# Splitting and turning the gathered rows for two tiles at once in a recommender tower

**Profile.** The page is one execution under the profiler, slowest core; times in us unless marked ns, Lnnn a source line. Parts: engine busy times, 40 slices in busy tenths (PEclk is TensorE's granted clock), DMA queues, the critical chain, the costliest instruction groups (busy, mean ns, idle before and its releaser), DMA issues.

```text
span 777.1 us, 11504 instructions
## 1 busy us (share of the span) xinstructions
PE 677.1 (87%) x3186; PEld 505.6 (65%) x3186; DVE 601.2 (77%) x1748; ACT 512.8 (66%) x1489; POOL 516.3 (66%) x485
## 2 busy tenths in 40 slices
PE   1688989888888998989898998989898898999998
PEld 1356666666666866666676776666666686667765
DVE  1568988979798487979888758988889758878930
ACT  2458776767677476776768557677767637776732
POOL 6737877778786747868687756877777735555640
PEclk9979999999999999999999999999999999999999
DMA  9200000000000000000000000000000000100000
GB/s 309 79 5 3 4 3 2 3 3 3 4 2 3 3 2 3 3 3 2 3 3 3 3 3 2 4 2 4 3 3 3 3 1 1 68 2 0 2 1 0
DMA packets 8777, 10.70 MB, mean 14 GB/s; under 512 B 3792, under 2 KB 7504, under 8 KB 8457
## 3 DMA queue, kind: packets, MB, share of 16 engines
q1 hardware_dynamic: 3593, 8.65, 3.2%
q0 software_dynamic: 5120, 1.32, 1.8%
HBM read 9.96 MB, written 0.00 MB: 13 GB/s over the span
## 4 chain that ended last, share of the span: by engine, by line
PE 41%; ACT 24%; DVE 22%; issue 6%; POOL 1%; ACTq 0%; POOLq 0%; DVEq 0%
DVE sum_d L554 12%; ACT products L394 10%; PE bank L665 7%; PE bank L667 7%; PE bank L666 7%; DVE z_low L522 5%; PE bank L688 4%; PE bank L680 3%; ACT z L358 3%; ACT z_high L354 3%; PE bank L640 2%; ACT feat L332 2%; PE bank L633 2%; ACT G L332 2%; PE bank L641 2%
## 5 line engine op out<-in xcount | busy, mean ns | idle before, releaser
L554 DVE SCALAR_TENSOR_TENSOR sum_d<-bank,x0T,sum_d 128x128 f32<-128x128 f32 x1280 | 346.2, 339 | 39.8 <-PE bank L667 39.7
L394 ACT ACTIVATE products<-bank,x0T 128x128 f32<-128x128 f32 x768 | 220.2, 373 | 175.3 <-PE bank L667 173.2
L665 PE MATMUL bank<-w_high,x_high 128*128 128x512 f32 (+1 forms) x640 | 275.3, 430 | 9.8 <-DVE sum_d L554 7.0
L667 PE MATMUL bank<-w_high,x_low 128*128 128x512 f32 (+1 forms) x640 | 248.7, 389 | 0.0
L666 PE MATMUL bank<-w_low,x_high 128*128 128x512 f32 (+1 forms) x640 | 248.1, 388 | 0.0
L289 POOL DMA_INDIRECT feat<-in_tables,idx x160 | 170.4, 1065 | 35.0 <-issue 18.7
L298 POOL TENSOR_TENSOR sum_a<-products 128x512 f32<-128x512 f32 x64 | 86.4, 1349 | 150.9 <-ACT products L394 150.8
L665 PEld LDWEIGHTS bank<-w_high,x_high 128*128 128x128 f32 x640 | 121.4, 190 | 42.2 <-DVE sum_d L554 14.6
L666 PEld LDWEIGHTS bank<-w_low,x_high 128*128 128x128 f32 x640 | 121.2, 189 | 24.6
L667 PEld LDWEIGHTS bank<-w_high,x_low 128*128 128x128 f32 x640 | 120.7, 189 | 24.6
L522 DVE TENSOR_TENSOR z_low<-z,z_high 128x512 fp32r<-128x512 f32 x96 | 100.1, 1043 | 29.4 <-ACT z L358 28.7
(11 more groups left out here) (67 smaller groups left out, 627.0 us busy)
## 6 DMA issues: line engine op xcount, KB each, us to landing
feat<-in_tables,idx POOLq DMA_INDIRECT x160, 2.5
G<-in_w SPq DMA_DIRECT2D x1, 2496.0 KB, 9.3
w_sb<-in_w SPq DMA_DIRECT2D x1, 2496.0 KB, 15.7
feat<-in_wt SPq DMA_DIRECT2D x1, 768.0 KB, 5.2
feat<-in_wt SPq DMA_DIRECT2D x1, 512.0 KB, 6.3
G<-in_w0a SPq DMA_DIRECT2D x1, 448.0 KB, 3.6
G<-in_w0b SPq DMA_DIRECT2D x1, 448.0 KB, 4.3
G<-in_selections SPq DMA_DIRECT2D x1, 438.3 KB, 5.0
```

The source lines that it names most:

```text
L394: last = nc.scalar.activation(dst[:, at + i * HID:at + (i + 1) * HID], src[:, i * HID:(i + 1) * HID], ACT.Copy, scale=x0_column(t, c, j))
L554: nc.vector.scalar_tensor_tensor(sum_d[:, n % 2, at], src[:, at], x0_column(t, c, j), so_far, ALU.mult, ALU.add).then_inc(d_done, 1)
L665: mm(dst, x1_high[:, t % 2, at], w1_high[:, cols], start=True, stop=False)
L667: mm(dst, x1_low[:, t % 2, at], w1_high[:, cols], start=False, stop=True).then_inc(p_full, 1)
```

**Old kernel.**

- time, median of 3 runs: 779.43 us (779.08 to 779.72)
- profiled execution: time, span: 778.91 us, 777.1 us
- TensorE (PE) busy: 677.1 us, 87% of the span
- VectorE (DVE) busy: 601.2 us, 77%
- GpSimd (POOL) busy: 516.3 us, 66%
- ScalarE (ACT) busy: 512.8 us, 66%
- PE busy between 220 and 720 us: 447.96 of 500 us
- granted TensorE clock, 40 to 50 us, 50 to 60 us, elsewhere after 60 us: 0.71, 0.77, 1.00

**Reference program.**

```python
def _cin_layer(X0, Xi, W, b):
    H = W.shape[0]
    F0_, Fi = (X0.shape[1], Xi.shape[1])
    Wr = W.reshape(H, F0_, Fi)
    return jnp.einsum('hjk,bjd,bkd->bhd', Wr, X0, Xi) + b[None, :, None]
...
e = jnp.stack([tbl_0[ids[:, 0]], ..., tbl_38[ids[:, 38]]], axis=1)
X0 = Xi = e
for W, b in Ws:                      # three layers, H = 128
    Xi = _cin_layer(X0, Xi, W, b)
    res.append(Xi.sum(axis=2))
h = jnp.concatenate([jnp.concatenate(res, axis=1), dense_ctx], axis=1)
h = jnp.maximum(h @ W_top1 + b_top1, 0.0)
h = jnp.maximum(h @ W_top2 + b_top2, 0.0)
y = h @ W_top3
```

**Change tried.** From the third tile on, two tiles form a unit: 20 gathers put two fields (instead of four) of 64 rows side by side, so that one spread, one split and two turns of 8 dimensions each serve two tiles. The operations of a split keep their shapes; a turn has 8 matmuls of 64 columns, where a tile's had 16 of 32. The split of a unit stands in the even tiles, at slots 0 to 12 (before: in every tile at slots 10 to 22), its turns at slots 22 and 31 (before: slot 26), and the transpose of x0 moves from slot 33 to 35. The whole square stands one slot after the selection instead of two, directly behind the high one. GpSimd issues 40 gathers (before: 32) ahead of its first addition. The DMA of W2 waits until the second tile's rows are gathered. TensorE gets more filling matmuls at the start, the turned parts lie in 8 tile buffers (before: 2), and two small staging buffers for the dense context move into those.

```diff
-LANES = P // ROWS
-FIELD_GROUPS = (FIELDS + LANES - 1) // LANES
-LANE_FIELDS = LANES * FIELD_GROUPS
+
+UNITS = [(0, 1), (1, 1)] + [(t, 2) for t in range(2, TILES, 2)]
+ALL_FIELDS = FIELDS + 1
+
+
+def unit_rows(u):
+    return ROWS * UNITS[u][1]
+
+
+def lanes_of(u):
+    return P // unit_rows(u)
+
+
+def gathers_of(u):
+    return ALL_FIELDS // lanes_of(u)
+
+
+def unit_of(t):
+    return t if t < 2 else t // 2 + 1
+
+
+
+FIRST_GATHER = [sum(map(gathers_of, range(u))) for u in range(len(UNITS))]
+ALL_GATHERS = sum(map(gathers_of, range(len(UNITS))))
+EMB_AT = [0, ALL_FIELDS // 4 * DIM] + [u % 2 * (ALL_FIELDS // 2 * DIM) for u in range(1, len(UNITS) - 1)]
+EMB_COLUMNS = ALL_FIELDS * DIM
+
+REPLACES = [[], [], [], [0, 1]] + [[u - 2] for u in range(4, len(UNITS))]
 PARTS = 3
-STACK = PARTS * LANE_FIELDS
+STACK = PARTS * ALL_FIELDS
 L0_TILES = 7
...
 SELECT_AT = [0, 4, 9, 13, 18, 22, 27]
-HIGH_AFTER, WHOLE_AFTER, LOW_AFTER = 1, 2, 3
+HIGH_AFTER, WHOLE_AFTER, LOW_AFTER = 1, 1, 3
...
 G_AT = 8
 X1_AT = 34
-X0_AT = 33
+X0_AT = 35
...
-SPLIT_AT = [10, 13, 16, 19, 22]
-TURN_AT = 26
+SPLIT_AT = [0, 3, 6, 9, 12]
+TURN_AT = [22, 31]
+PART_TILES = 8
 L2_TILE = 0
 G_BUFFER = [0, 1, 2, 0]
-GATHERS_BEFORE = 32
-GATHERS_PER_CHUNK = [3, 3, 2] + [3, 2, 3, 2] * 16
-
-CLOCK_BEFORE_TURNS, CLOCK_BEFORE_SUMS = 9, 3
+GATHERS_BEFORE = 40
+GATHERS_PER_CHUNK = [3] * 14 + [2, 3] * 25
+
+CLOCK_FIRST, CLOCK_BEFORE_TURNS, CLOCK_BEFORE_SUMS = 16, 12, 3
...
+def unit_at(t):
+
+    return unit_of(t + 2) if t % 2 == 0 and t + 2 < TILES else None
+
+
 def turns_at(t, s):
 
     if t == 0 and s == SECOND_TURN_AT:
-        return 1
-    return t + 2 if s == TURN_AT and t + 2 < TILES else None
+        return 1, 0
+    return (unit_at(t), TURN_AT.index(s)) if s in TURN_AT and unit_at(t) is not None else None
+
+
+
+
+TURNS = [2, 1] + [2] * (len(UNITS) - 2)
...
-        parts = sb("parts", [STACK, 2, TILE], BF16)
+        parts = sb("parts", [STACK, PART_TILES, TILE], BF16)
         context_rows = 3 * LAST_ROWS
-        context_stage = sb("context_stage", [context_rows, BATCH])
-        context_w_stage = sb("context_w_stage", [context_rows, TOP1])
+        context_stage, context_w_stage = (parts[0:context_rows, n:n + 2, :].rearrange("p t c -> p (t c)").bitcast(F32)
+                                          for n in (0, 2))
...
         def tile_columns(t, at=0, size=TILE):
-            return parts[:, t % 2, at:at + size]
-
-        def turned_columns(t, of=slice(0, DIM)):
-
-            return parts[:, t % 2, :].rearrange("p (b d) -> p b d", d=DIM)[:, :, of]
+            return parts[:, t % PART_TILES, at:at + size]
+
+        def turn_dims(u, n):
+            return slice(DIM // TURNS[u] * n, DIM // TURNS[u] * (n + 1))
+
+        def turned_columns(u, n):
+
+            first, tiles = UNITS[u]
+            first %= PART_TILES
+            columns = parts[:, first:first + tiles, :].rearrange("p t (b d) -> p (t b) d", d=DIM)
+            return columns[:, :, turn_dims(u, n)]
+
+        def turn_bank(u, n, bank):
+            columns = DIM // TURNS[u] * unit_rows(u)
+            return bank[0:STACK, 0:columns].rearrange("p (d b) -> p b d", b=unit_rows(u))
+
+        def turned_through(u, n):
+            return sum(TURNS[:u]) + n + 1
+
+        def columns_by_lanes(a, u, at):
+
+            return a[:, at[0]:at[1]] if lanes_of(u) == 4 else a[:, at[1]:at[2]]
...
             sp.dma_start(w1_stage, w1).then_inc(w1_in, DMA_INC)
+            sp.wait_ge(gathered[1], gathers_of(1) * DMA_INC)
             sp.dma_start(w2_sb[:], w2).then_inc(w2_in, DMA_INC)
-            sp.dma_start(context_w_stage[:], wt1_dense).then_inc(context_in, DMA_INC)
-            sp.dma_start(context_stage[:], dense).then_inc(context_in, DMA_INC)
-
-            sp.wait_ge(misc_kept, KEPT["turn", TILES - 1])
+
+            sp.wait_ge(misc_kept, KEPT["turn", (len(UNITS) - 1, 1)])
             sp.dma_start(wt1_sb, wt1[0:3 * P, :].rearrange("(c p) n -> p c n", p=P)).then_inc(wt_in, DMA_INC)
             sp.dma_start(wt2_sb, wt2.rearrange("(c p) n -> p c n", p=P)).then_inc(wt_in, DMA_INC)
+
+            sp.wait_ge(misc_kept, KEPT["x0", TILES - PART_TILES // 2 - 1])
+            sp.wait_ge(l0_selected, L0_TILES * (TILES - PART_TILES // 2))
+            sp.dma_start(context_w_stage, wt1_dense).then_inc(context_in, DMA_INC)
+            sp.dma_start(context_stage, dense).then_inc(context_in, DMA_INC)
...
-            def gather(t, g):
-                if g == 0 and t >= 2:
-                    pool.wait_ge(spread_ready, t - 1)
-                at = t * FIELD_GROUPS + g
-                pool.indirect_dma_start(emb[:, t % 2, g * DIM:(g + 1) * DIM], None, tables,
+            def gather(u, g):
+                if g == 0:
+                    for before in REPLACES[u]:
+                        pool.wait_ge(spread_ready, before + 1)
+                at = FIRST_GATHER[u] + g
+                pool.indirect_dma_start(emb[:, EMB_AT[u] + g * DIM:EMB_AT[u] + (g + 1) * DIM], None, tables,
                                         bass.IndirectOffsetOnAxis(ap=idx[:, at:at + 1], axis=0)
-                                        ).then_inc(gathered[t % 2], DMA_INC)
+                                        ).then_inc(gathered[u], DMA_INC)
...
-            todo = [(t, g) for t in range(TILES) for g in range(FIELD_GROUPS)]
+            todo = [(u, g) for u in range(len(UNITS)) for g in range(gathers_of(u))]
...
-            def high(t):
-                act.wait_ge(spread_ready, t + 1)
-                wait(act, turned, t + 1 if t else 0)
+            def high(u):
+                act.wait_ge(spread_ready, u + 1)
+                if u:
+                    act.wait_ge(turned, turned_through(u - 1, TURNS[u - 1] - 1))
                 copy(split[:, :, 0, :], spread).then_inc(high_ready, 1)
 
-            def middle(t):
-                act.wait_ge(rest_ready, t + 1)
+            def middle(u):
+                act.wait_ge(rest_ready, u + 1)
                 copy(split[:, :, 1, :], rest).then_inc(mid_ready, 1)
 
-            def keep_turn(t):
-                act.wait_ge(turned, t + 2)
-                copy(turned_columns(t), bank_m[0:STACK, :].rearrange("p (d b) -> p b d", d=DIM)).then_inc(misc_kept, 1)
+            def keep_turn(u, n):
+                act.wait_ge(turned, turned_through(u, n))
+                copy(turned_columns(u, n), turn_bank(u, n, bank_m)).then_inc(misc_kept, 1)
...
         def _(dve):
-            def spread_lanes(t):
-                dve.wait_ge(gathered[t % 2], FIELD_GROUPS * DMA_INC * (t // 2 + 1))
-                wait(dve, high_ready, t)
-                shape = [P, DIM, FIELD_GROUPS, LANES]
+            def spread_lanes(u):
+                dve.wait_ge(gathered[u], gathers_of(u) * DMA_INC)
+                wait(dve, high_ready, u)
+                lanes = lanes_of(u)
+                shape = [P, DIM, gathers_of(u), lanes]
+                rows = emb[:, EMB_AT[u]:EMB_AT[u] + gathers_of(u) * DIM].rearrange("p (g d) -> p d g", d=DIM)
+                here = columns_by_lanes(lanes_sb, u, (0, 4, 6))
                 nc.vector.tensor_tensor(
-                    spread.rearrange("p d (g n) -> p d g n", n=LANES),
-                    emb[:, t % 2, :].rearrange("p (g d) -> p d g", d=DIM).unsqueeze(3).to_broadcast(shape),
-                    lanes_sb[:].unsqueeze(1).unsqueeze(1).to_broadcast(shape), ALU.mult).then_inc(spread_ready, 1)
-
-            def take_rest(t):
-                dve.wait_ge(spread_ready, t + 1)
-                dve.wait_ge(high_ready, t + 1)
-                wait(dve, mid_ready, t)
+                    spread.rearrange("p d (g n) -> p d g n", n=lanes), rows.unsqueeze(3).to_broadcast(shape),
+                    here.unsqueeze(1).unsqueeze(1).to_broadcast(shape), ALU.mult).then_inc(spread_ready, 1)
+
+            def take_rest(u):
+                dve.wait_ge(spread_ready, u + 1)
+                dve.wait_ge(high_ready, u + 1)
+                wait(dve, mid_ready, u)
                 nc.vector.tensor_tensor(rest, spread, split[:, :, 0, :], ALU.subtract).then_inc(rest_ready, 1)
...
-            def turn(t, of, dst):
-                for n, d in enumerate(range(of.start, of.stop)):
-                    last = mm(dst[0:STACK, ROWS * n:ROWS * (n + 1)], split[:, d].rearrange("p a f -> p (a f)"),
-                              eye_bf[:], start=True, stop=True)
+            def turn(u, n, bank):
+                of, rows = turn_dims(u, n), unit_rows(u)
+                for i, d in enumerate(range(of.start, of.stop)):
+                    last = mm(bank[0:STACK, rows * i:rows * (i + 1)], split[:, d].rearrange("p a f -> p (a f)"),
+                              columns_by_lanes(eye_bf, u, (0, ROWS, 3 * ROWS)), start=True, stop=True)
                 last.then_inc(turned, 1)
...
             last.then_inc(taken_off, 1)
             pe.wait_ge(sel_ready, 1)
+            keep_clock(CLOCK_FIRST)
             pe.wait_ge(spread_ready, 1)
             keep_clock(CLOCK_BEFORE_TURNS)
```

(101 more changed lines are left out.)

**Effect.** Run time went down by 4.1%.

The changed kernel takes 747.68 us (median of 4 runs, 746.84 to 748.45), the kernel before 779.58 us beside it (779.08 to 780.27). The ratio is 0.959, with a 95% interval of 0.9573 to 0.9607: 31.9 us less.

A forecast was written before the change was run, and what follows sets the result against it. No one engine fills the loop; a chain of waits passes between DVE, ACT and TensorE. From 779.4 us, less 17.5 for splits and 5 for the square, plus 6 at the start: 763 us, range 752 to 776.

The forecast's parts named there:

- The whole square: Moved directly behind the high one, it frees the selection's bank earlier; three of seven squares had products between; 5 us gained.
- The price of a split: Each split saved in the loop takes away DVE, ACT and PE work, 2.5 us of it on the chain; 7 make 17.5 us.
- sixteen turn matmuls: Part of each split saved: the turn's matmuls on PE, about 1.5 us.
- The loss at the start: VectorE meets the third unit's spread before its first sum and waits for the 40th gather until about 58 us; 6 us lost.
- Sending W2 later: At the start, it lets the first rows land sooner, but the gathers, issued one by one, hide that.
- the route to the slower end: Start stall of 9 us, 12 with TensorE at half clock; splits saved fill idle time, give 8 us; 783 us; slower 0.10.
- 1.15 us for the spread: VectorE's spread in each split saved, said to stand on the chain of waits, at 1.15 us.
- mean of 1.63 us for the low: The low in each split saved, taken away with a rest; the low alone put at 1.63 us.

**Why the prediction was wrong.**

The direction was right and the size was not: 763 us, with 752 to 776, was forecast, and 747.7 us was measured. The main cause of the measured gain is the split-and-turn work, in two ways: a better place for it (14.2 us, of which the turn's place makes 11.2) and half as much of it (about 16 us from the third tile on, of which the start takes some 8 back). The first was not seen at all. The whole square brought 9.6 us more.

**The step that failed: a split was priced only by the work that it takes away.** The prediction let seven splits of fourteen vanish, at 2.5 us each, and put the move to other slots at nothing. Before, a turn stood two slots ahead of layer 2's product; both go through one PSUM bank, and TensorE waited for ScalarE's copy 11.2 us in all (13 times, at most 0.9 us). The new slots leave more room. With splits and turns moved to the new slots and still one per tile, the kernel took 765.2 us, 14.2 less than before, and that wait was gone; with the splits moved and the turn left at its old slot it took 776.5 us, and the wait was back (11.3 us). The turn's place is thus worth 11.2 us in the kernel before, and the wait was printed on the page before, in the idle time of that product. The Trainium skill, page "Perfetto Trace Analysis", section "Optimization Strategy", asks for just this: find the gaps on the engine that matters and what blocks each. The trace agrees, with 11.2 us of gap and 11.2 us of gain.

**The price of a split was about right.** The kernel with one split per tile at the new slots took 765.2 us; with pairs, and everything else of the change but the whole square, it took 757.3 us. From the start of tile 2 to the end the traces of the two have 630.9 and 614.8 us, 16.1 us less, with six splits for twelve (the seventh that is saved lies ahead of that). Tiles 8 and 12, which hold layer 3 as well, make 4.0 us of the 16.1; why was not taken apart. The plain tiles 6 and 7 fell together from 83.7 to 81.5 us, and 10 and 11 from 83.6 to 81.3: 2.2 to 2.3 us for a split saved, beside 2.5 forecast. Up to 0.4 us of that may be the later transpose of x0, which shortened some tiles by 0.4 us when it was moved alone (1.3 us in all). Of the parts, sixteen turn matmuls were put at 1.5 us of TensorE; their row gave 17.6 us busy for 16 tiles, 1.1 us a tile, and at full clock they take 0.85 us (565.30 to 566.15 us before).

**The whole square was put too low.** 5 us were forecast, since only three of seven squares had products in between. With the square put back, the changed kernel took 757.3 us, so it is worth 9.6 us there. In the kernel before, alone, it brought 6.7 us. There, the time it won at the selections (their wait fell from 35.7 to 8.7 us) was partly lost again at the turn, whose wait for VectorE's low rose from 1.5 to 8.3 us, and at layer 1's products, whose wait for the high square rose from 9.2 to 14.0 us. In the changed kernel the selections waited 30.8 us with the square put back and 11.4 us without, so half of what that wait lost became time.

**The loss at the start was right in size.** 6 us were forecast, from a VectorE that waits for the 40th gather until about 58 us; the wait ended at 58.4 us, and tile 1 began 6.5 us later than before (96.6 instead of 90.1 us). But the picture was incomplete. With the first pair's split put later, which takes VectorE's wait away, the kernel took 743.8 us, only 3.9 us less, because GpSimd, busy with 40 gathers, then held TensorE for 4.6 us. Sending W2 later was expected to land the first rows sooner and to be hidden by the gathers. The first rows did come sooner: VectorE's first spread began 3.7 us and the loop 3.6 us earlier. In the changed kernel the stall swallows that, since its end hangs on a chain of gathers that runs from 4.09 to 56.1 us without a break. Neither W2's place nor the additional filling matmuls were tried by themselves, and what the low clock cost at the start stays open.

**The sum.** From kernel to kernel: splits and turns at the new slots 14.2 us; pairs and the rest 7.9 us (16.1 saved from tile 2 on, about 8 lost ahead of it: tile 2 begins at 140.0 us instead of 132.0); the square 9.6 us. That makes 31.7 us, beside 31.9 measured; such a row of differences adds up by its making and confirms nothing by itself. The shares also hang on the order: pairs at the old slots did not run, and with half the turns about half of the 11.2 us of waits might have gone as well. Forecast were 17.5 for the splits and 5 for the square, less 6 for the start. Of the route to the slower end, the first half came about in part: the stall was there, with a granted clock of 0.72 still between 60 and 70 us, and tile 0 took 10.0 us longer. Its second half, splits that only filled idle time, did not: the odd tiles from tile 3 on are 3.5 to 4.2 us shorter.

**What to carry to other kernels.**

When a diff moves an operation to another slot, look up what the neighbours of its old and new slots share with it, a bank above all; idle time put down to a copy out of a shared bank can be a gain that needs no work removed (here 11.2 us of wait, 11.2 us of time). When a wait in front of one engine is shortened, ask which input it will meet next: part of the gain is given back there until that one moves too (27 us less wait at the selections were worth 6.7 us alone). And work issued one by one ahead of a loop can cost twice: by the arrival of its last piece, and by the engine that issues it.

**What the runs showed of the hardware.**

A VectorE operation with two operands in SBUF waited inside its own duration for a GpSimd addition that ran at that time. Timelines of VectorE and of GpSimd in tile 10 of the changed kernel:

```profile
479.47 1.97 DVE L558 TENSOR_TENSOR feat<-feat,lanes_sb 128x640 f32<-128x640 f32 x1
481.37 1.11 DVE L612 SCALAR_TENSOR_TENSOR sum_d<-bank,x0T,first_products 128x128 f32<-128x128 f32 x4
482.40 1.11 DVE L612 SCALAR_TENSOR_TENSOR sum_d<-bank,x0T,sum_d 128x128 f32<-128x128 f32 x4
```

```profile
479.46 1.29 POOL L354 TENSOR_TENSOR sum_a<-sum_a,products 128x512 f32<-128x512 f32 x1
...
482.30 1.30 POOL L354 TENSOR_TENSOR sum_a<-sum_a,sum_d 128x512 f32<-128x512 f32 x1
```

The spread takes 1.97 us when it starts just behind an addition of 1.29 us, and 0.82 us at 58.40 us, with no addition about. Four sums that read the PSUM bank take 1.11 us beside the next addition, and 1.12 us at 59.15 us without one. The Trainium skill, page "SBUF — State Buffer", section "SBUF: two separate sides", has VectorE and GpSimd share a port pair as an exclusive lock, which the one that starts first holds for the whole instruction; the trace agrees, with the spread 1.15 us longer. Over the whole trace, the five spreads of the changed kernel that met an addition under way took 1.16 to 1.18 us longer than the shortest, and the other four at most 0.02 us; no sum took more than 0.03 us longer than the shortest. The prediction's 1.15 us for the spread thus held such a wait, and so may its mean of 1.63 us for the low, which takes 0.81 us at 43.69 us.

GpSimd's gathers went out 1.25 us apart at best (0.94 to 0.95 us and 0.30 us between), before and after alike: in the changed kernel 40 of them fill the time from 4.1 to 57.1 us, 1.33 us each on average.
